# The last groups of a loop, a layered weight update and a recall in four pieces in a vision tower on eight cores

### What is the reference?

```python
h = patches @ W.T + b                        # 16 images x 784 tokens, 64 features
x = layernorm(h)
# first pass, over every token of every image: gradient of a two-layer memory
keys, queries, values = x @ Wk, x @ Wq, x @ Wv
alr = sigmoid(x @ Wlr + blr) * 0.1
preds = lmm(Ws, bs, keys)                    # x = x + silu(x @ Ws[i] + bs[i]), i = 0, 1
g = grad(sum(alr * mean((preds - values) ** 2)))
nWs = Ws * (1 - LR * WD) - LR * g / (abs(g) + 1e-8)      # the same for the biases
# second pass, on the core's own two images
h = h + lmm(nWs, nbs, queries)               # the recall
x = layernorm(h)
y = x + causal_attention(rmsnorm(x))
probs = softmax(rmsnorm(y) @ router.T)       # the best 2 of 8 experts
out = sum(weight_e * (silu(y_ @ w1_e.T) * (y_ @ w3_e.T)) @ w2_e.T for e in range(8))
result = h + y + out
```

### What does the change do?

It has five parts. In the last group of the loop the product that closes the error's sum (kmv) is put ahead of the transposes, and the first chunk of the queries is computed inside that group. The transposes of the last group's gradients go to two other PSUM banks, and the transposes of the tokens `h` and the second query chunk go behind the fold. The fold and the update are done by layer, each with its own signal. The recall runs in four pieces of 224, 224, 224 and 112 tokens, each with its own bank, where two chunks were. In the experts the mains of two pairs stand in a row ahead of their tails, except for the last two pairs.

```diff
+RECALL_PIECES = [(0, 2), (2, 4), (4, 6), (6, 7)]
...
-        END_BANKS = (B_Z1 + 1, B_Z1)
-        XC_BANK, LAYER1_BANK, LAYER2_BANK, VAR_BANK = 0, 4, 2, 4
+        END_BANKS = (B_Z2, B_KMV)
+        XC_BANK, VAR_BANK = 0, 4
+        LAYER1_BANK, LAYER2_BANK = [4, 5, 7, 3], [0, 2, 1, 6]
...
 # TensorE, in the loop
                     same_half(B_Z2, lambda r: w_w1[r, :], s1, g, False, True).then_inc(S["z2_ps"], 1)
+                    if g == GROUPS - 1:
+
+                        pe.wait_ge(S["early_ps"], 2 * g + 2)
+                        same_half(B_KMV, own_half, s1, g, False, True).then_inc(S["kmv_ps"], 1)
...
+                if g == GROUPS - 1:
+
+                    pe.wait_ge(S["later_loaded"], 16 * len(LATER_LOADS))
+                    pe.wait_ge(S["curve1"], 3 * g + 2)
+                    by_image(QUERY_BANK[0], lambda r: wq_pair[r, r], xt, 0).then_inc(S["query_ps"], 1)
                 if g >= 1:
 
                     pe.wait_ge(S["dz1_ready"], g)
...
-                if g < GROUPS:
+                if g < GROUPS - 1:
 
                     pe.wait_ge(S["early_ps"], 2 * g + 2)
                     same_half(B_KMV, own_half, s1, g, False, True).then_inc(S["kmv_ps"], 1)
...
 # TensorE, behind the loop
-            pe.wait_ge(S["curve2"], 3 * end + 2)
+
+            pe.wait_ge(S["gsum_ready"], 1)
+            mm(P[:, B_DA, 0:D], wk_less0[0:D, :], gsum[0:D, 0:D], start=True, stop=True)
+            for l in range(2):
+                if l:
+                    mm(P[:, B_DA + 1, 0:D], wk_less0[:], gsum[:, D:2 * D], start=True, stop=True)
+                for half in range(2):
+                    last = mm(P[half * D:(half + 1) * D, B_DA + l, D:D + 1], gsum[0:1, l * D:(l + 1) * D], ident[0:1, 0:1],
+                              start=True, stop=True)
+                last.then_inc(S["gfold_ps"], 1)
+
+            by_image(QUERY_BANK[1], lambda r: wq_pair[r, r], xt, 1).then_inc(S["query_ps"], 1)
             for c, (t0, t1) in enumerate(CHUNKS):
                 for t in range(t0, t1):
                     last = nc.tensor.transpose(P[:, H_BANK[c], (t - t0) * TP:(t - t0 + 1) * TP],
                                                h_pair[:, t, :, :].rearrange("p i f -> p (i f)"), ident[0:TP, 0:TP])
                 last.then_inc(S["h_ps"], 1)
...
             def recall():
 
                 pe.wait_ge(S["nws_ready"], 1)
                 pe.wait_ge(S["h_saved"], 2)
+                for q in range(4):
+                    pe.wait_ge(S["q_saved"], q // 2 + 1)
+                    by_piece(LAYER1_BANK[q], lambda r: nws[r, 0, 0:D], queries, q).then_inc(S["recall1_ps"], 1)
+                pe.wait_ge(S["nws_ready"], 2)
+                for q in range(4):
+
+                    pe.wait_ge(S["a1_ready"], q + 1)
+                    by_piece(LAYER2_BANK[q], lambda r: nws[r, 1, 0:D], recall_1, q).then_inc(S["recall2_ps"], 1)
+                yield
+
+            def memory():
+
                 for c in range(2):
-                    pe.wait_ge(S["recalled"], c + 1)
+                    pe.wait_ge(S["recalled"], 2 * c + 2)
                     by_image(XC_BANK + c, lambda r: centre[r, :], recall_2, c).then_inc(S["xc_ps"], 1)
...
 # TensorE, experts
                         g = n // 3 - 1
-                        mains(g)
                         if 8 * j + g >= 14:
+                            mains(g)
                             tails((g,))
                         elif g % 2:
+                            mains(g - 1)
+                            mains(g)
                             tails((g - 1, g))
...
 # ScalarE
             def recall():
 
+                act.wait_ge(S["gsum_ready"], 1)
+                for c in range(2):
+                    act.wait_ge(S["query_ps"], c + 1)
+                    copy(queries[:, tok_cols(c)], P[:, QUERY_BANK[c], 0:width(c)]).then_inc(S["q_saved"], 1)
                 for c in range(2):
                     act.wait_ge(S["h_ps"], c + 1)
                     copy(h_own[:, tok_cols(c)], P[:, H_BANK[c], 0:width(c)]).then_inc(S["h_saved"], 1)
...
-                    for c in range(2):
-                        act.wait_ge(S[given], c + 1)
-                        nc.scalar.activation(dst[:, tok_cols(c)], P[:, bank + c, 0:width(c)], ACT.Silu,
+                    for q in range(4):
+                        act.wait_ge(S[given], q + 1)
+                        nc.scalar.activation(dst[:, piece_cols(q)], P[:, bank[q], 0:piece_width(q)], ACT.Silu,
                                              bias=nws[:, layer, D:D + 1]).then_inc(S[done], 1)
...
 # VectorE
-            dve.wait_ge(S["gfold_ps"], 1)
-            fold = P[:, B_DA:B_DA + 2, 0:D + 1]
             small = EPS_ADAM * 2 * D / MAX_ALR
-            link(V.tensor_scalar(gtmp[:], fold, -1.0, small, ALU.mult, ALU.add))
-            link(V.scalar_tensor_tensor(gtmp[:], fold, small, gtmp[:], ALU.add, ALU.max))
-            link(V.reciprocal(gtmp[:], gtmp[:]))
-            link(V.scalar_tensor_tensor(gtmp[:], fold, LR, gtmp[:], ALU.mult, ALU.mult))
-            V.tensor_tensor(nws[:], nws[:], gtmp[:], ALU.add).then_inc(S["nws_ready"], 1)
+            for l in range(2):
+                dve.wait_ge(S["gfold_ps"], l + 1)
+                fold, step = P[:, B_DA + l, 0:D + 1], gtmp[:, l, :]
+                link(V.tensor_scalar(step, fold, -1.0, small, ALU.mult, ALU.add))
+                link(V.scalar_tensor_tensor(step, fold, small, step, ALU.add, ALU.max))
+                link(V.reciprocal(step, step))
+                link(V.scalar_tensor_tensor(step, fold, LR, step, ALU.mult, ALU.mult))
+                V.tensor_tensor(nws[:, l, :], nws[:, l, :], step, ALU.add).then_inc(S["nws_ready"], 1)
...
+                for q in range(4):
+                    cols = piece_cols(q)
+
+                    dve.wait_ge(S["q_saved"], q // 2 + 1)
+                    dve.wait_ge(S["recall_silu1"], q + 1)
                     V.tensor_tensor(recall_1[:, cols], silu_1[:, cols], queries[:, cols], ALU.add).then_inc(S["a1_ready"], 1)
                 dve.wait_ge(S["h_saved"], 2)
...
+                for half in range(2):
+                    for q in (2 * half, 2 * half + 1):
+                        cols = piece_cols(q)
+                        dve.wait_ge(S["a1_ready"], q + 1)
+                        V.tensor_tensor(with_1[:, cols], recall_1[:, cols], h_own[:, cols], ALU.add).then_inc(S["with_1"], 1)
+                    for q in (2 * half, 2 * half + 1):
+                        cols = piece_cols(q)
+                        dve.wait_ge(S["with_1"], q + 1)
+                        dve.wait_ge(S["recall_silu2"], q + 1)
+                        V.tensor_tensor(recall_2[:, cols], with_1[:, cols], silu_2[:, cols], ALU.add).then_inc(S["recalled"], 1)
                 yield
```

More of the change, by code:

```diff
@@ L299, in width, with piece_cols, piece_width @@
             return (CHUNKS[c][1] - CHUNKS[c][0]) * TP
+        def piece_cols(q):
+            t0, t1 = RECALL_PIECES[q]
+            return slice(t0 * TP, t1 * TP)
+        def piece_width(q):
+            return (RECALL_PIECES[q][1] - RECALL_PIECES[q][0]) * TP
         def in_turn(order, **stages):
@@ L585, in recall @@
             def recall():
-                pool.wait_ge(S["nws_ready"], 1)
+                pool.wait_ge(S["nws_ready"], 2)
                 for k in range(OWN):
@@ L789, in _, with by_image @@
             own_half = lambda r: ident[r, r]
+            def by_image(bank, weights, moving, c, first=True, last=True):
+                for r in halves:
+                    ins = mm(P[r, bank, 0:width(c)], weights(r), moving[r, tok_cols(c)], start=first, stop=last)
+                return ins
             pe.wait_ge(S["set_done"], 1)
@@ L866, in _ @@
             pe.wait_ge(S["kmv_used"], GROUPS)
-            pe.wait_ge(S["curve1"], 3 * end + 2)
+            pe.wait_ge(S["curve2"], 3 * end + 2)
             to_rows(dz2f, end, END_BANKS, 0, own_half, "dz_turned")
@@ L883, in _, with by_piece @@
                 last.then_inc(S["h_ps"], 1)
[L886 to L898, removed]
+            weights_split = S["weights_split"]
+            def by_piece(bank, weights, moving, q):
                 for r in halves:
-                    ins = mm(P[r, bank, 0:width(c)], weights(r), moving[r, tok_cols(c)], start=first, stop=last)
+                    ins = mm(P[r, bank, 0:piece_width(q)], weights(r), moving[r, piece_cols(q)], start=True, stop=True)
                 return ins
-            for c in range(2):
-                by_image(QUERY_BANK[c], lambda r: wq_pair[r, r], xt, c).then_inc(S["query_ps"], 1)
-            weights_split = S["weights_split"]
             def recall():
@@ L1327, in recall @@
                     copy(h_own[:, tok_cols(c)], P[:, H_BANK[c], 0:width(c)]).then_inc(S["h_saved"], 1)
-                for c in range(2):
-                    act.wait_ge(S["query_ps"], c + 1)
-                    copy(queries[:, tok_cols(c)], P[:, QUERY_BANK[c], 0:width(c)]).then_inc(S["q_saved"], 1)
```

(19 more changed lines are left out.)

### What does the profiler show before the change?

How to read it: one execution, slowest core, us unless ns; L and a number is a source line. 1 busy time by engine, 2 the same in 40 slices (tenths; PEclk the granted TensorE clock), 3 DMA queues, 4 the chain that set the end, 5 groups by cost and what they waited for, 6 DMA issues and landing times.

```text
span 313.7 us, 7765 instructions; the slowest of 8 cores (311.0 to 313.7 us)
## 1 busy us (share of the span) xinstructions
PE 273.3 (87%) x3168; PEld 167.9 (54%) x3168; DVE 205.8 (66%) x486; ACT 180.2 (57%) x343; POOL 43.1 (14%) x65
## 2 busy tenths in 40 slices
PE   0888588999999999777779789998979996999996
PEld 0233135667667767632667445555537553675673
DVE  0435837788788888454898867764466768455663
ACT  1499787767767774148747255666856362333440
POOL 8000300000000000041020021033220212030222
PEclk9999879999999999799969789999999998699999
DMA  6999200000000000000000000000001410132000
GB/s 127 275 288 217 58 3 3 2 4 4 2 4 2 2 6 4 2 0 0 0 2 1 0 0 2 1 0 2 2 2 53 112 45 1 64 107 65 0 17 11
DMA packets 6994, 11.71 MB, mean 37 GB/s; under 512 B 3056, under 2 KB 5776, under 8 KB 6832
## 3 DMA queue, kind: packets, MB, share of 16 engines
q1 hardware_dynamic: 6960, 11.23, 14.1%
HBM read 10.77 MB, written 0.45 MB: 36 GB/s over the span
## 4 chain that ended last, share of the span: by engine, by line
PE 66%; DVE 14%; ACT 8%; issue 5%; DMA 4%; POOL 1%; SPq 1%; DVEq 0%; ACTq 0%
PE P L727 11%; PE P L1153 10%; PE P L780 8%; PE P L770 7%; PE P L1020 5%; DMA x1f<-in_patches 4%; PE P L721 3%; PE P L1073 3%; PE P L1166 3%; PE P L1060 2%; PE P L1178 2%; PE P L706 2%; ACT pt L1434 2%; DVE sq L1763 2%; PE P L901 1%
## 5 line engine op out<-in xcount | busy, mean ns | idle before, releaser
L1492 ACT ACTIVATE su<-P 128x448 f32<-128x448 f32 (+3 forms) x48 | 23.7, 498 | 40.7 <-PE P L1153 35.0
L1153 PE MATMUL P<-xm,wmh 128*128 128x448 f32 (+3 forms) x96 | 36.6, 383 | 3.2 <-DVE hh L1908 3.0
L1434 ACT ACTIVATE pt<-P 112x672 f32<-112x672 f32 (+3 forms) x44 | 27.2, 644 | 19.6 <-PE P L1060 19.1
L1908 DVE TENSOR_TENSOR hh<-su,P 128x448 f32<-128x448 f32 (+3 forms) x48 | 26.3, 560 | 14.5 <-ACT su L1492 11.8
L1153 PE MATMUL P<-xm,wml 128*128 128x448 f32 (+3 forms) x96 | 33.4, 350 | 0.0
L1020 PE MATMUL P<-kx,qx 128*112 128x336 f32 (+4 forms) x80 | 27.6, 392 | 4.3 <-DVE mx L1763 2.2
L1236 ACT ACTIVATE si<-P,fraw 128x512 f32<-128x512 f32 (+1 forms) x26 | 17.6, 676 | 23.7 <-PE P L721 23.7
L780 PEld LDWEIGHTS P<-dz_rows,xs_rows 128*128 128x128 f32 x192 | 23.5, 199 | 9.0 <-DVE dz_rows L1618 8.8
L1153 PEld LDWEIGHTS P<-xm,wmh 128*128 128x128 f32 (+1 forms) x96 | 18.0, 188 | 16.5 <-issue 6.1
L780 PE MATMUL P<-dz_rows,xs_rows 128*128 128x128 f32 x192 | 26.1, 290 | 0.0
L1060 PE MATMUL P<-qx,kx 128*112 128x336 f32 (+2 forms) x88 | 22.1, 347 | 3.5 <-ACT pt L1434 1.9
(11 more groups left out here) (230 smaller groups left out, 601.0 us busy)
## 6 DMA issues: line engine op xcount, KB each, us to landing
pt<-wts_rows SPq DMA_DIRECT2D x16, 112.0 KB, 2.8
x1f<-in_patches SPq DMA_DIRECT2D x2, 768.0 KB, 12.3
mraw<-in_w SPq DMA_DIRECT2D x2, 724.0 KB, 18.5
pt<-wts_rows SPq DMA_DIRECT2D x16, 84.0 KB, 2.7
x1f<-in_patches SPq DMA_DIRECT2D x1, 832.0 KB, 14.3
con<-in_con SPq DMA_DIRECT2D x1, 734.5 KB, 16.2
rope<-in_rope SPq DMA_DIRECT2D x1, 588.0 KB, 16.7
x1f<-in_patches SPq DMA_DIRECT2D x1, 512.0 KB, 8.5
```

Of the source, the lines that this page charges most:

```text
L1153: last = mm(P[0:m, b + n % 2, 0:width(c)], w[:, o:o + m], xm[j][:, tok_cols(c)], start=(w is wmh), stop=(w is wml))
L1434: nc.scalar.activation(pt[0:TP, (11 * i + n) % 2, 2 * hp:2 * hp + 2, q0:q1], P[0:TP, b:b + 2, unread:unread + q1 - q0], ACT.Exp, scale=flo ...
L1492: nc.scalar.activation(su[0:r, n % 2, 0:w], P[0:r, 2 + n % 2, 0:w], ACT.Silu).then_inc(S["silu_done"], 1)
L1908: V.tensor_tensor(hh[0:r, (8 * j + g) % 4, m % 3, 0:w], su[0:r, m % 2, 0:w], P[0:r, 4 + m % 2, 0:w], ALU.mult).then_inc(S["hh_ready"], 1)
```

### How long did it take before?

| what | value |
|---|---|
| time, median of 3 runs | 316.49 us (316.01 to 329.89) |
| the profiled execution | 315.51 us, span of its slowest core 313.7 us |
| spans of the eight cores | 311.0 to 313.7 us |
| PE (TensorE) busy | 273.3 us, 87% |
| DVE (VectorE) busy | 205.8 us, 66% |
| ACT (ScalarE) busy | 180.2 us, 57% |
| share of PE in the chain that ended last | 66% |

### What was predicted before the run?

The prediction took the kernel as latency-bound from the loop's last group to the norm, with TensorE saturated in the experts. Terms 0.7 + 0.2 + 0.5 + 0.4 + 0.6 = 2.4 us off 316.5 gave 314.1 us, 311.6 to 316.4 in eight cases of ten.

### What happened to the run time?

The kernel now needs 1.2% less time.

The changed kernel took 311.83 us (median of 4 runs, 310.54 to 312.06). Against the kernel before, the ratio is 0.9881, 95% interval [0.9849, 0.9912]: 1.2% or 3.8 us faster. The spans of the eight cores were 311.0 to 313.7 us before and are 305.9 to 310.3 us now.

What follows compares the result with a forecast made beforehand.

Steps and rivals of the forecast that it cites:

- The chain of waits in the last group: Last group of the loop: with kmv ahead of the transposes, error, dz2f and first gradient half come about 0.7 us sooner.
- The clock: Gradient products behind the loop's last group: query products fill idle time; up to 1 us if clock holds, counted 0.2.
- The update by layer: Update before the recall: some 0.8 us leaves the path, but the recall waits for later copies of h; counted 0.5.
- The recall in pieces: Recall, first product to centring product, 4.87 us before: pieces shorten each link; counted 0.4 us.
- The feared cost: Recall: VectorE gets twelve additions for six, and the second chunk's centring needs the last piece; no separate size given.
- The experts: Experts, TensorE saturated: mains in a row save switches between product kinds and hide waits for tails, about 0.6 us.
- The bursts that might have starved ScalarE and VectorE: Experts: seven bursts at 0.5 us cost 3.5 us against 1.8 us kept in front, giving 318.2 us; no chance stated.
- What the front saved was handed on in full: Between the loop's last group and the norm: what follows starts when the chain ends, so time saved should reach the end.

### Why was the prediction right, and which terms were mis-sized?

The prediction was a gain of 2.4 us, to 314.1 us; measured were 311.83 us and a gain of 3.8 us, inside the range of 311.6 to 316.4 us but close to its lower end. That the sum came out in the range is in part luck: one of its five terms was too large, and three were half of what was measured or less.

**The main cause is the order of the loop's last group.** With that order alone put back, and all else of the change kept, the kernel took 0.9972 [0.9934, 1.001] of the time before, against 0.9881 with it: of the 1.2% gained 0.9% is gone. On the mean of the eight cores the way from the last wide group's `dz2f` to the end took 187.53 us before, 183.33 us after and 185.88 us with the order put back, so 2.55 us of 4.20 us. Three places make up nearly all of it: 0.90 us of shorter chain through the last group (4.82 to 3.92 us), 0.83 us of mean clock loss behind it, and 0.78 us between the gradient's sum and the recall, because the first query chunk need not be computed there. The two moves overlap: kmv put back alone cost 0.92 us and the first query chunk put back alone 0.49 us, both together 2.55 us, as the clock fell only with both put back.

**The chain of waits in the last group: the step was right.** The prediction took about 0.7 us from VectorE's idle 0.81 us before the error, once the kmv product, which closes the error's sum, stands ahead of the transposes. Measured: 0.90 us (4.82 to 3.92 us), and it comes from kmv alone: 3.93 us with the queries put back, 4.82 us with kmv put back.

**The clock: the mechanism was named, the size was too small.** The prediction gave 0.2 us for a clock that might hold, and "up to 1 us" if it did, as the query products fill idle time. Before, on five of eight cores, TensorE fell to 1.2 GHz right behind the last group, and the stage from the last `dz2f` to the gradient's sum took 5.1 to 5.3 us there against 3.7 us on the other three. After, it took 3.83 us on all eight. That is about 1.4 us on a core that had the slow stretch and 0.78 us on the mean. On a core that fell eight gradient products took up to 2.07 us, on one that didn't 1.16 us. In the 4.00 us ahead TensorE had been busy for 2.10 to 2.15 us before, and for 3.73 us in the changed kernel. Two runs split the cause: with the early kmv alone (3.10 us busy), or with the query products in the gap alone (2.85 us busy), no core fell to the lower level. With neither in place 12 of 24 cores had done so (in three kernels), with at least one in place none of 40 (in five kernels). So the fall goes with the order, but why half of the cores kept the upper level behind the same 2.10 us isn't settled.

The Trainium skill, page "TensorE: Matmul & The Clock Gate", section "What's actually happening", states that the gate sets the clock by how busy TensorE has been recently; the trace agrees in so far as only kernels with 2.10 to 2.15 of 4.00 us busy showed the fall, none with 2.85 us or more. Its section "HAM oscillation — how this bites in real kernels" puts the abstract rule in terms of idle gaps, and tells of long waits for a DMA. Here the gaps named by the profile were VectorE's to end, 1.07 us or less each, and the clock fell all the same; the measurement decides, and short gaps that follow each other closely have to be looked at too.

**The update by layer: too large in the prediction.** It counted 0.5 us; the stage from the gradient's sum to the recall got 0.19 us shorter. The arithmetic did get shorter: the reciprocal over 65 columns took 0.57 us where it took 0.97 us over 130, and the first layer's weights were ready at 135.79 us, 1.18 us ahead of the recall's first product at 136.97 us (times of core 5). But the recall also waits for the copies of `h`, which the change put last, and which ended at 136.87 us. The prediction named this wait and took off too little for it. With both query chunks behind the fold the stage took 4.60 us, longer than the 4.01 us before the change: the split update, with the copies of `h` last, gains here only in company with the early query chunk. Neither the update nor the place of `h` was put back by itself, so their shares stay open.

**The recall in pieces: right in kind, half the size.** The prediction counted 0.4 us, as VectorE has twice the additions and the second half comes later. Measured: the recall's chain went from 4.86 to 3.78 us, and the stage behind it from 4.41 to 4.63 us, 0.86 us in all; with the recall alone put back to two chunks the two stages took 0.94 us more. The feared cost is there, but it is 0.22 us. Twice as many additions cost little because they weren't twice as long in sum: four additions by pieces took 1.34 us from start to end where two by chunks took 1.04 us. The Trainium skill, page "VectorE: DVE Perf Modes", section "The TRN2 errata — SBUF-src ops pay a fixed extra latency per instruction", states that VectorE pays a fixed cost for each instruction, and the trace agrees: an addition took 0.27 us over 112 columns, 0.39 us over 224 and 0.62 us over 448, so half the columns take more than half the time.

**The experts: right for the mains, and a clock gain that wasn't foreseen.** The prediction counted 0.6 us for mains in a row. At a like clock the mains in a row are worth 0.4 to 0.7 us. The stage as a whole got 1.49 us shorter on the mean of the cores, more than the mains account for: six of eight cores now spent 3.4 us at the lower level in its middle, where seven of eight had spent 6.8 us. With the mains put back it was four of eight, with the mains alone changed three of eight, with any other part put back seven of eight. Which part of the change brings how much of this isn't settled. In the time of the whole kernel the mains alone gave a ratio of 0.9946 [0.9898, 0.9993] to the kernel before, but with them alone put back the kernel lost nothing that can be seen (0.986 [0.9834, 0.9886]). The bursts that might have starved ScalarE and VectorE did no harm that the stage shows: in the chain of waits the mains and tails of two pairs (2.56 us) stand between up steps without idle time.

**Where the gain did not get lost.** Attention took 89.68 us before and 89.71 us after. What the front saved was handed on in full, as the prediction said.

### What carries over to other kernels?

When TensorE waits several times in a short stretch, price the waits twice: once as time on the chain, and once for what the work behind them costs if the clock falls (here 1.4 us on a core, behind two waits of 1.07 and 0.78 us). Independent products that are due a little later belong in such a gap; here either they or a shorter gap was enough. When a step is split so that its first half is ready sooner, list everything else that the next step waits for: here the recall also waited for a copy of other data, and of 0.8 us looked for 0.19 us was left.

### What did the runs show of the hardware?

The clock fell behind a stretch in which no single wait of TensorE was longer than 1.07 us, with 2.10 to 2.15 us busy of 4.00 us, on 12 of 24 cores; with 2.85, 3.10 and 3.73 us of 4.00 us it did not on any of 40. The same program showed the fall on some cores and not on others (five of eight, and two of eight in a kernel of the same loop), so one core's trace doesn't tell whether a kernel is subject to it. Apart from such stretches the stages ahead of the attention repeat from core to core and from kernel to kernel to 0.02 us where the code is the same: stages tell apart what the time of the whole, with intervals of 0.3 to 0.6% on either side, can't.
